# Two attention blocks on eight cores: the weights' folding of the first block split and put first, that of the second moved into step 0, with the vectors' transfer first and a third scores buffer in step 0

## The chip, the cores and the metric

The kernel runs on the eight NeuronCores of one Trainium2 chip. Each core computes four of the 32 images, without any exchange with the others. The metric is the device time of the slowest core in microseconds; the kernel before took 294.44 us, the median of three runs (294.41 to 294.74).

## What is computed

Two blocks of self-attention over an image of 128 channels and 32 x 32 = 1024 tokens, one after the other. Both are, with their own weights (the first has 32 groups, the second 8):

```python
xn = (x - mean) * rsqrt(var + 1e-5) * gamma + beta      # mean, var per group of channels
q, k, v = Wq @ xn + bq, Wk @ xn + bk, Wv @ xn + bv
attn = softmax(q.T @ k * 128 ** -0.5)                   # 1024 x 1024
out  = x + Wo @ (v @ attn.T) + bo
```

All in float32.

## The kernel before

**Folding.** Before any image is projected, the weights of each block `l` are folded on the chip (`setup`, L478 to L491): `Wq.T Wk` scaled becomes `g_t`, so that one projection `g = g_t @ xn` takes the place of q and k; `Wv`, `Wo` become the first 128 columns of `ext_t`, whose last two columns are `Wq.T bk` and give a term per row of the scores; three vectors of one column each are `g_bias`, `r_bias` and `b_out`. These are six matmuls of plain float32 (each is two passes of TensorE) into one PSUM bank: `setup_bank`, half of `ps_scores1` for block 0 and `ps_out` for block 1. ScalarE copies `g_t` high when all six are done (L388), VectorE makes the rest with five small operations (`setup_g`, L649 and L651, and `setup_rest`, L657 to L659).

**Precision.** Large products are made of a high and a low part of each operand: three matmuls of fp32r take the place of one (L496 to L498, and L559 to L562 for the scores). ScalarE makes the high part from PSUM, VectorE the low part as the difference.

**Work.** Eight works run one after another: four images through block 0, the same four through block 1. The front of a work `f` normalises the image (`statistics`, `spreads`, `variance`, GpSimd's `rstd`, `gain_and_shift`, `hn` and its high and low parts), and projects: `q0` and `q1` (the two halves of g), `v0`, `v1`, `v2` (three pieces of v). Step `a` has eight slots, one for each tile of 128 query tokens. In a slot TensorE makes the scores of a tile (six matmuls into one of two buffers `ps_scores`), VectorE its maxima with the row term added (L763), ScalarE the exponential (L434), VectorE the reciprocal of the sum; the division of a tile is ScalarE's or GpSimd's. TensorE transposes the quotients of the work in hand or of the one before (L593, into `ps_trans`), ScalarE and VectorE split them, and TensorE multiplies them with v into `ps_out`.

**Order.** Each engine's program is written out by hand as a queue, in order. The front of work 0 is a prologue, in this order on TensorE: 8 warming matmuls on the identity, group means, 2 warming, group variances, `setup(0)`, `setup(1)`, 3 warming, `q0`, `v0`. Where later projections stand is told by the tables `BEHIND_SCORES`, `BEHIND_TRANSPOSES` and `AT_END`: in step 0, `q1`, `v1`, `v2` of work 0 stand behind the scores of tiles 0, 1 and 2, the mean and the variance of work 1 at slots 2 and 3. In the first front `var`, `q0`, `v0`, `v1`, `v2` of work 0 use the halves of `ps_trans`, which is free until the first transposes in slot 6 of step 0. In step 0 the scores of tile `t` wait until the exponential of tile `t - 2` has read the buffer.

**Transfers.** SyncE's queue issues all: the two halves of image 0, the weights of block 0, the vectors (a column for each bias, gamma and beta, 128 x 12), image 1, the weights of block 1, images 2 and 3 (L313 to L320).

Of the kernel before, what the change touches and what calls it, by code (L numbers as in the profile page):

```python
# [18 lines left out]
F32 = mybir.dt.float32  # L19
# [27 lines left out]
MATRICES = ("q", "k", "v", "o_t")  # L47
VECTORS = ("gamma", "beta", "bq", "bk", "bv", "bo")


def start(f):
# [9 lines left out]
                 (0, 6): (1, "q0"), (0, 7): (1, "v0"), (1, 0): (1, "q1"), (1, 1): (1, "v1"), (1, 2): (1, "v2")}  # L61
BEHIND_TRANSPOSES = {}
# [31 lines left out]
def two_blocks(nc, x, weights, vectors, out):  # L94
    ctx = ExitStack()
    with ctx:
# [11 lines left out]
        w_raw = [sb(f"w_raw{l}", [P, len(MATRICES), C]) for l in (0, 1)]  # L108
# [52 lines left out]
        consts_made = sem("consts_made")  # L161
        setup_pe = sem("setup_pe")
# [36 lines left out]
        SETUP_ACT, SETUP_G, SETUP_DVE = 1, 2, 5  # L199
# [11 lines left out]
        def matrix(l, name):  # L211
            return w_raw[l][:, MATRICES.index(name), :]
# [6 lines left out]
        FIRST_BANK = {"var": 0, "q0": 1, "v0": 0, "v1": 1, "v2": 0}  # L219

        def trans_half(f, name):

            return FIRST_BANK.get(name) if f == 0 else None

        def bank(f, name):

            half = trans_half(f, name)
            return ps_front[:, :] if half is None else ps_trans[:, half * HALF:(half + 1) * HALF]

        def emptied_before(f, name):  # L230

            return max([i + 1 for i in range(use(f, name)) if trans_half(*ORDER[i]) == trans_half(f, name)], default=0)
# [56 lines left out]
        def setup_bank(l):  # L289

            return ps_scores[1][:, HALF:N] if l == 0 else ps_out[:, :]
# [19 lines left out]
        def _(sp):  # L311
# [3 lines left out]
            sp.dma_start(w_raw[0][:, :, :], weights[0]).then_inc(weights_loaded[0], 16)  # L315
            sp.dma_start(column[:, :], vectors).then_inc(vectors_loaded, 16)
            sp.dma_start(image[1][:, :], images[1]).then_inc(image_loaded[1], 16)
            sp.dma_start(w_raw[1][:, :, :], weights[1]).then_inc(weights_loaded[1], 16)
# [15 lines left out]
        def _(pool):  # L334
# [49 lines left out]
        def _(act):  # L384
            def setup(l):

                act.wait_ge(setup_pe, l + 1)
                act.activation(g_t[l][HIGH][:, :], setup_bank(l)[:, 0:C], ACT.Copy, scale=SCALE).then_inc(setup_act, 1)  # L388
# [39 lines left out]
            def exponentials(n, a, parity, tile):  # L428
# [5 lines left out]
                act.activation(probs[parity][:, tile, :], ps_scores[tile % 2][:, :], ACT.Exp, scale=-1.0,  # L434
# [9 lines left out]
            def step(a, parity, before, now, after):  # L444
                for slot in range(TILES):
# [25 lines left out]
        def _(pe):  # L471
# [5 lines left out]
            def setup(l):  # L477
# [10 lines left out]
                pe.matmul(bank_[:, biases:biases + 1], matrix(l, "k"), vector(l, "bq"), start=True, stop=True)  # L488
                pe.matmul(bank_[:, biases + 1:biases + 2], vector(l, "bq").broadcast_to([P, P]), vector(l, "bk"),
                          start=True, stop=True)  # L490
                pe.matmul(bank_[:, biases + 2:biases + 3], matrix(l, "o_t"), vector(l, "bv"),  # L491
# [40 lines left out]
            def front(f, parity, work):  # L532
                pe.wait_ge(consts_made, IDENTITY_MADE)
                warm(8)
# [5 lines left out]
                setup(1)  # L540
# [325 lines left out]
```

## Time and profile before

| what | value |
|---|---|
| runs | 294.41, 294.44, 294.74 us |
| profiled execution, span of the slowest core (4) | 292.3 us |
| spans of the eight cores | 290.3 to 292.3 us |
| TensorE (PE) busy | 279.4 us, 96% |
| VectorE (DVE) busy | 235.8 us, 81% |
| ScalarE (ACT) busy | 215.3 us, 74% |
| GpSimd (POOL) busy | 75.6 us, 26% |

The profiled execution is one execution of the same program; its own time is known as its span, from the first to the last instruction on the slowest core. The median of the runs is 2.1 us above that span. Busy shares are averages over the whole span; the first 20 us, in which the weights and the first image arrive and are prepared, differ from the rest.

### The profile page before, as it was taken

The page shows a single profiled execution, that of the slowest core. Times are in us where ns is not written, and L with a number is a line of the kernel's source. Part 1 is how long each engine was busy: PE and PEld are TensorE (multiplying, and loading weights), DVE is VectorE, ACT ScalarE, POOL GpSimd, SP SyncE. Part 2 cuts the span into 40 slices and gives each one's busy share as a digit, 9 for nine tenths or more (in the row PEclk, how much of TensorE's full clock was granted, in tenths as well). Part 3 has the DMA queues.
Part 4 walks back from the last instruction along what each step waited for, and adds up shares of the span by engine and source line. Part 5 has one row for each costly group of instructions (what it writes and reads, how often), then busy time and mean ns, then how long its engine had stood idle before and what let it go on. Part 6 is the DMA issues. An engine that isn't in the chain of part 4 may idle for free.

```text
span 292.3 us, 4345 instructions; the slowest of 8 cores (290.3 to 292.3 us)
## 1 busy us (share of the span) xinstructions
PE 279.4 (96%) x1538; PEld 235.1 (80%) x1538; DVE 235.8 (81%) x514; ACT 215.3 (74%) x355; POOL 75.6 (26%) x45
## 2 busy tenths in 40 slices
PE   6898789999999999999999999999999999999995
PEld 5876567788888888888888888888888888888883
DVE  2568948889889897989889887989889887787663
ACT  1227878788976897788876897778876898777841
POOL 3004430263004330263004330163004330343000
PEclk9579999999999999999999999999999999999999
DMA  6500000000000000000000000000100010000100
GB/s 160 200 2 1 0 0 0 3 0 0 2 1 0 2 0 0 2 0 4 0 0 0 2 0 0 2 1 3 72 1 2 0 49 23 3 0 0 74 36 36
DMA packets 1893, 5.00 MB, mean 17 GB/s; under 512 B 336, under 2 KB 336, under 8 KB 1872
## 3 DMA queue, kind: packets, MB, share of 16 engines
q1 hardware_dynamic: 1872, 4.73, 5.0%
q8 instruction: 12, 0.20, 0.3%
q14 instruction: 9, 0.07, 0.1%
HBM read 2.63 MB, written 2.10 MB: 16 GB/s over the span
## 4 chain that ended last, share of the span: by engine, by line
PE 84%; DVE 7%; ACT 4%; DMA 2%; issue 1%; SPq 0%; DVEq 0%
PE ps_trans L593 16%; PE ps_out L496 10%; PE ps_out L498 10%; PE ps_out L497 10%; PE ps_scores L559 9%; PE ps_scores L560 9%; PE ps_scores L562 8%; PE ps_front L525 4%; DVE ps_scores L763 3%; DMA column<-in_vectors 2%; ACT probs L434 2%; PE ps_scores L593 1%; DVE probs_t_low L780 1%; ACT probs L441 1%; PE ps_front L498 1%
## 5 line engine op out<-in xcount | busy, mean ns | idle before, releaser
L365 POOL TENSOR_SCALAR probs<-probs,inv_sum 128x1024 f32<-128x1024 f32 x24 | 68.6, 2856 | 89.1 <-DVE inv_sum L771 89.1
L780 DVE TENSOR_TENSOR probs_t_low<-ps_trans,probs_t_high 128x512 fp32r<-128x512 f32 x120 | 77.1, 684 | 11.3 <-ACT probs_t_high L425 10.4
L425 ACT ACTIVATE probs_t_high<-ps_trans 128x512 fp32r<-128x512 f32 x120 | 64.9, 594 | 25.8 <-PE ps_trans L593 23.7
L763 DVE CUSTOM_DVE_ANT_0 ps_scores<-ps_scores,row_term 128x1024 f32<-128x1024 f32 x64 | 78.4, 1225 | 5.0 <-PE ps_scores L562 3.6
L434 ACT ACTIVATE probs<-ps_scores,neg_max 128x1024 f32<-128x1024 f32 x64 | 71.6, 1119 | 9.5 <-DVE neg_max L763 9.3
L593 PE MATMUL ps_trans<-identity,probs 128*128 128x128 f32 x480 | 62.6, 273 | 2.0 <-DVE probs_t_low L780 2.0
L593 PEld LDWEIGHTS ps_trans<-identity,probs 128*128 128x128 f32 x480 | 55.5, 140 | 9.5 <-DVE probs_t_low L780 2.9
L496 PE MATMUL ps_out<-probs_t_high,v_high 128*128 128x512 f32 x128 | 55.9, 437 | 0.0
L559 PE MATMUL ps_scores<-hn_s_high,g_high 128*128 128x512 f32 x128 | 52.6, 411 | 1.7 <-ACT probs L434 1.4
L498 PE MATMUL ps_out<-probs_t_high,v_low 128*128 128x512 f32 x128 | 50.4, 393 | 0.0
L560 PE MATMUL ps_scores<-hn_s_low,g_high 128*128 128x512 f32 x128 | 50.3, 393 | 0.0
L497 PE MATMUL ps_out<-probs_t_low,v_high 128*128 128x512 f32 x128 | 50.2, 392 | 0.0
L441 ACT ACTIVATE probs<-probs,inv_sum 128x1024 f32<-128x1024 f32 x40 | 45.8, 1145 | 0.8 <-DVE inv_sum L771 0.8
L562 PE MATMUL ps_scores<-hn_s_high,g_low 128*128 128x512 f32 x128 | 39.7, 391 | 0.0
L359 POOL TENSOR_TENSOR rstd<-var_eps,minus_half 128x1 f32<-128x1 f32 x8 | 4.5, 567 | 104.3 <-DVE var_eps L688 104.3
L559 PEld LDWEIGHTS ps_scores<-hn_s_high,g_high 128*128 128x128 f32 x128 | 24.2, 189 | 7.4 <-ACT probs L434 2.4
L498 PEld LDWEIGHTS ps_out<-probs_t_high,v_low 128*128 128x128 f32 x128 | 24.0, 188 | 5.7
L562 PEld LDWEIGHTS ps_scores<-hn_s_high,g_low 128*128 128x128 f32 x128 | 24.0, 188 | 5.4
L560 PEld LDWEIGHTS ps_scores<-hn_s_low,g_high 128*128 128x128 f32 x128 | 24.2, 189 | 4.4
L496 PEld LDWEIGHTS ps_out<-probs_t_high,v_high 128*128 128x128 f32 x128 | 24.2, 189 | 3.7 <-DVE probs_t_low L780 0.5
L497 PEld LDWEIGHTS ps_out<-probs_t_low,v_high 128*128 128x128 f32 x128 | 24.3, 190 | 2.9
L405 ACT ACTIVATE v_high<-ps_front 128x384 fp32r<-128x384 f32 (+1 forms) x21 | 9.6, 456 | 13.5 <-PE ps_front L525 12.8
(104 smaller groups left out, 264.3 us busy)
## 6 DMA issues: line engine op xcount, KB each, us to landing
image<-in_x SPq DMA_DIRECT2D x3, 512.0 KB, 8.5
out<-result SPq DMA_DIRECT2D x3, 512.0 KB, 2.6
image<-in_x SPq DMA_DIRECT2D x2, 256.0 KB, 3.0
w_raw<-in_weights SPq DMA_DIRECT2D x2, 256.0 KB, 6.7
out<-result SPq DMA_DIRECT2D x2, 256.0 KB, 2.0
column<-in_vectors SPq DMA_DIRECT2D x1, 6.0 KB, 5.9
```

The lines of the kernel that those rows point to most:

```text
L365: pool.tensor_scalar(probs[parity][:, tile, :], probs[parity][:, tile, :], inv_sum[parity][:, tile:tile + 1], None, ALU.mult).then_inc(poo ...
L425: act.activation(probs_t[slot % 2][HIGH][:, part], trans_banks(slot, now)[:, part], ACT.Copy) \
L434: act.activation(probs[parity][:, tile, :], ps_scores[tile % 2][:, :], ACT.Exp, scale=-1.0, bias=neg_max[parity][:, tile:tile + 1], accum_ ...
L496: pe.matmul(ps, stationary[HIGH], moving[HIGH], start=start, stop=False)
L497: pe.matmul(ps, stationary[HIGH], moving[LOW], start=False, stop=False)
L498: return pe.matmul(ps, stationary[LOW], moving[HIGH], start=False, stop=stop)
L559: pe.matmul(ps, queries[HIGH], hn_split[parity][HIGH][:, keys], start=True, stop=False)
L560: pe.matmul(ps, queries[HIGH], hn_split[parity][LOW][:, keys], start=False, stop=False)
L562: mm = pe.matmul(ps, queries[LOW], hn_split[parity][HIGH][:, keys], start=False, stop=True)
L593: mm = pe.transpose(trans_banks(slot, now)[:, at:at + P], probs[parity][:, 4 * half + j, key:key + P], identity[:, :])
L763: dve.tensor_tensor_reduce(out=ps_scores[tile % 2][:, :], in0=ps_scores[tile % 2][:, :], in1=row_term[parity][:, tile:tile + 1].broadcast_ ...
L780: dve.tensor_tensor(low_part[:, part], trans_banks(slot, now)[:, part], high_part[:, part].bitcast(F32), ALU.subtract).then_inc(trans_empt ...
```

## The change

- The vectors are fetched by a transfer that ScalarE's queue issues as its first instruction, not by SyncE's fourth.
- `w_raw` has two more columns ahead of each matrix. GpSimd copies `bk` into those of the k matrix, so that one matmul of 130 columns makes `Wq.T Wk` and `Wq.T bk`. The folding is five matmuls. The first two (`g_t` with two columns for `ext_t`, and `g_bias`) give a signal of their own, on which ScalarE's copy starts; they have their own bank for block 0.
- `setup(1)` moves from the prologue into slot 3 of step 0 on TensorE, ScalarE and VectorE.
- On VectorE, `setup_rest(0)` stands behind both halves of `hn` low. Warming matmuls are 9, 2 and 2.
- `var`, `v0` and `v1` of work 0 use the output bank, `q0` and `v2` use `ps_front`. `ps_trans` is a third buffer for the scores of tiles 0 to 5 of step 0 (it holds tiles 2 and 5), so that in those slots the scores wait for an exponential three tiles back.

```diff
+SECOND_SETUP = (0, 3)
-        w_raw = [sb(f"w_raw{l}", [P, len(MATRICES), C]) for l in (0, 1)]
+        w_raw = [sb(f"w_raw{l}", [P, len(MATRICES), PAD + C]) for l in (0, 1)]
...
-        FIRST_BANK = {"var": 0, "q0": 1, "v0": 0, "v1": 1, "v2": 0}
+        IN_OUTPUT_BANK = ("var", "v0", "v1")
...
+        def scores_banks(a, tile):
+            return [*ps_scores, ps_trans][tile % 3] if a == 0 and tile < 6 else ps_scores[tile % 2]
+
+        def exp_before_scores(a, tile):
+            return max(tile - 2, 0) if a == 0 and tile < 6 else tile - 2 if a == 0 else 8 * a + tile - 1
...
-            sp.dma_start(column[:, :], vectors).then_inc(vectors_loaded, 16)
...
+            pool.wait_ge(vectors_loaded, 16)
+            for l in (0, 1):
+                pool.tensor_scalar(w_raw[l][:, MATRICES.index("k"), 0:PAD], vector(l, "bk").broadcast_to([P, PAD]), 1.0, None, ALU.mult) \
+                    .then_inc(bk_placed, 1)
...
+            act.dma_start(column[:, :], vectors).then_inc(vectors_loaded, 16)
...
-                pe.wait_ge(vectors_loaded, 16)
-                bank_ = setup_bank(l)
-                biases = C + EXT
-                pe.matmul(bank_[:, 0:C], matrix(l, "q"), matrix(l, "k"), start=True, stop=True)
-                pe.matmul(bank_[:, C:2 * C], matrix(l, "v"), matrix(l, "o_t"), start=True, stop=True)
-                pe.matmul(bank_[:, 2 * C:biases], matrix(l, "q"), vector(l, "bk").broadcast_to([P, EXT - C]),
+                pe.wait_ge(bk_placed, l + 1)
+                if l == 1:
+
+                    pe.wait_ge(front_emptied, use(0, "v1") + 1)
+                scores_, rest = setup_banks(l)
+                pe.matmul(scores_[:, 0:PAD + C], matrix(l, "q"), bk_and_k(l), start=True, stop=True)
+                pe.matmul(scores_[:, PAD + C:PAD + C + 1], matrix(l, "k"), vector(l, "bq"),
+                          start=True, stop=True).then_inc(setup_pe, 1)
+                pe.matmul(rest[:, 0:C], matrix(l, "v"), matrix(l, "o_t"), start=True, stop=True)
...
-                warm(8)
+                warm(9)
...
                 setup(0)
-                setup(1)
-                warm(3)
+                warm(2)
...
                 if a == 0 and slot == 6:
-                    pe.wait_ge(front_emptied, use(0, "v2") + 1)
+
+                    pe.wait_ge(exp_done, 6)
...
                     make(BEHIND_SCORES.get((a, slot)))
+                    if (a, slot) == SECOND_SETUP:
+                        setup(1)
...
                 low_hn(f, 0)
-                setup_rest(0)
                 normalised(f, work.source, 1)
                 low_hn(f, 1)
-                setup_g(1)
-                setup_rest(1)
+                setup_rest(0)
...
+                    if (a, slot) == SECOND_SETUP:
+                        setup_g(1)
+                        setup_rest(1)
```

On TensorE in the prologue (`ps_scores` is block 0's folding bank, `ps_out` block 1's; L475 is a warming matmul) there stands before, from block 0's third folding matmul to the first of q0:

```order
L486 MATMUL ps_scores<-column,w_raw 128x2
L488 MATMUL ps_scores<-column,w_raw 128x1
L489 MATMUL ps_scores<-column 128x1
L491 MATMUL ps_scores<-column,w_raw 128x1
L484 MATMUL ps_out<-w_raw 128x128 [waits vectors_loaded,weights_loaded1]
L485 MATMUL ps_out<-w_raw 128x128
L486 MATMUL ps_out<-column,w_raw 128x2
L488 MATMUL ps_out<-column,w_raw 128x1
L489 MATMUL ps_out<-column 128x1
L491 MATMUL ps_out<-column,w_raw 128x1
L475 MATMUL ps_scores<-identity 128x128 x3
L496 MATMUL ps_trans<-hn_s_high,g_t_high 128x512 [waits hn_low_ready,setup_dve]
```

and now, from the variance matmul to q0's last:

```order
L547 MATMUL ps_out<-spread,averager 128x1 [waits stats_chain]
L522 MATMUL ps_scores<-w_raw 128x130 [waits bk_placed,weights_loaded0]
L523 MATMUL ps_scores<-column,w_raw 128x1
L525 MATMUL ps_scores<-w_raw 128x128
L526 MATMUL ps_scores<-column 128x1
L528 MATMUL ps_scores<-column,w_raw 128x1
L511 MATMUL ps_scores<-identity 128x128 x2
L533 MATMUL ps_front<-hn_s_high,g_t_high 128x512 [waits front_emptied,hn_low_ready,setup_dve]
L534 MATMUL ps_front<-hn_s_low,g_t_high 128x512
L535 MATMUL ps_front<-hn_s_high,g_t_low 128x512
```

Block 1's six matmuls are gone from here, and block 0's first two, with the two columns of `bk` in the first, stand ahead of the three that only `ext_t`, `r_bias` and `b_out` need.

On TensorE in step 0, from v1 to the scores of tile 3, before:

```order
L525 MATMUL ps_trans<-ext_t,hn 128x130 [waits front_emptied,hn_low_ready]
L525 MATMUL ps_trans<-ext_t,hn 128x130 x2
L559 MATMUL ps_scores<-hn_s_high,g_high 128x512 [waits exp_done]
L560 MATMUL ps_scores<-hn_s_low,g_high 128x512
L559 MATMUL ps_scores<-hn_s_high,g_high 128x512
L560 MATMUL ps_scores<-hn_s_low,g_high 128x512
L562 MATMUL ps_scores<-hn_s_high,g_low 128x512 x2
L525 MATMUL ps_trans<-ext_t,hn 128x130 [waits front_emptied,hn_low_ready]
L525 MATMUL ps_trans<-ext_t,hn 128x130
L510 MATMUL ps_front<-mean_var,averager 128x1 [waits front_emptied,stats_chain]
L559 MATMUL ps_scores<-hn_s_high,g_high 128x512 [waits exp_done]
```

and now:

```order
L562 MATMUL ps_out<-ext_t,hn 128x130 [waits front_emptied,hn_low_ready]
L562 MATMUL ps_out<-ext_t,hn 128x130 x2
L595 MATMUL ps_trans<-hn_s_high,g_high 128x512
L596 MATMUL ps_trans<-hn_s_low,g_high 128x512
L595 MATMUL ps_trans<-hn_s_high,g_high 128x512
L596 MATMUL ps_trans<-hn_s_low,g_high 128x512
L598 MATMUL ps_trans<-hn_s_high,g_low 128x512 x2
L562 MATMUL ps_front<-ext_t,hn 128x130 [waits front_emptied,hn_low_ready]
L562 MATMUL ps_front<-ext_t,hn 128x130
L547 MATMUL ps_front<-mean_var,averager 128x1 [waits front_emptied,stats_chain]
L595 MATMUL ps_scores<-hn_s_high,g_high 128x512 [waits exp_done]
```

The scores of tile 2 go to `ps_trans` and no longer wait for an exponential.

On VectorE in step 0, around the maxima of tile 3 (the first row of each), before:

```order
L763 ISA ps_scores,neg_max<-ps_scores,row_term 128x1024 [waits row_term_ready,scores_ready]
L763 ISA neg_max 128x1
L771 RECIPROCAL inv_sum<-row_sum 128x1 [waits exp_done]
L688 TENSOR_SCALAR var_eps<-ps_front 128x1 [waits front_filled,front_emptied]
L763 ISA ps_scores,neg_max<-ps_scores,row_term 128x1024 [waits stats_chain,row_term_ready,scores_ready]
```

and now:

```order
L804 ISA ps_scores,neg_max<-ps_scores,row_term 128x1024 [waits row_term_ready,scores_ready]
L804 ISA neg_max 128x1
L812 RECIPROCAL inv_sum<-row_sum 128x1 [waits exp_done]
L688 SCALAR_TENSOR_TENSOR g_t_low<-ps_out,g_t_high 128x128 [waits setup_act]
L691 TENSOR_SCALAR g_bias<-ps_out 128x1
L693 COPY ext_t<-ps_out 128x2
L699 COPY ext_t<-ps_out 128x128 [waits setup_pe]
L700 COPY r_bias<-ps_out 128x1
L701 TENSOR_TENSOR b_out<-ps_out,column 128x1
L730 TENSOR_SCALAR var_eps<-ps_front 128x1 [waits front_filled,front_emptied]
L804 ISA ps_scores,neg_max<-ps_scores,row_term 128x1024 [waits stats_chain,row_term_ready,scores_ready]
```

Six small operations of block 1's folding stand between the reciprocal and the variance.

## Rows read from the trace of the kernel before

**Rows 1.** The spans and mean granted clocks of four of the cores.

```profile
core 1: 290.3 us, clock 0.988
core 2: 291.9 us, clock 0.999
...
core 4: 292.3 us, clock 0.981
...
core 6: 292.2 us, clock 0.988
```

**Rows 2.** Core 4 by stretch: length, busy PE, PEld, DVE, ACT, POOL; granted clock.

```profile
14.00:18.00 4.00, 3.67 (x15) 3.08 (x13) 1.60 (x7) 0.98 (x2) 0.00 (x0) 0.50 0.00 0
...
52.00:84.00 32.00, 31.49 (x176) 26.25 (x175) 27.39 (x62) 25.16 (x42) 9.11 (x4) 1.00 0.01 1
```

**Rows 3.** The chain that ended last, core 4: start us, us, what.

```profile
2.17 5.93 DMA column<-in_vectors
...
10.93 0.75 PE ps_out L484 x2
...
13.60 1.49 PE ps_scores L475 x6
15.09 0.43 PE ps_trans L496
...
28.14 0.23 PE ps_scores L560
```

**Rows 4.** Timeline of core 4, the head: start us, us, engine, line, operation.

```profile
7.19 0.57 POOL L359 TENSOR_TENSOR rstd<-var_eps,minus_half 128x1 f32<-128x1 f32 x1 [3.58 <-DVE var_eps L688]
...
8.24 0.77 PE L484 MATMUL ps_scores<-w_raw 128*128 128x128 f32 x2 [1.40 <-DMA column<-in_vectors]
...
10.97 0.28 ACT L388 ACTIVATE g_t_high<-ps_scores 128x128 fp32r<-128x128 f32 x1 [8.90 <-PE ps_scores L491]
...
11.14 1.50 ACT L395 ACTIVATE hn_s_high<-image,shift,gain 128x512 fp32r<-128x512 f32 x2
...
12.05 0.69 DVE L714 TENSOR_TENSOR hn_s_low<-hn,hn_s_high 128x512 fp32r<-128x512 f32 x1 [0.42 <-ACT hn_s_high L395]
...
13.00 0.54 DVE L706 TENSOR_SCALAR hn<-image,gain,shift 128x512 f32<-128x512 f32 x1
...
14.18 0.28 DVE L649 SCALAR_TENSOR_TENSOR g_t_low<-ps_out,g_t_high 128x128 fp32r<-128x128 f32 x1
...
14.71 0.15 DVE L659 TENSOR_TENSOR b_out<-ps_out,column 128x1 f32<-128x1 f32 x1
...
14.74 0.77 PE L496 MATMUL ps_trans<-hn_s_high,g_t_high 128*128 128x512 f32 x1
...
18.01 0.67 PE L559 MATMUL ps_scores<-hn_s_high,g_high 128*128 128x512 f32 x1 [0.34 <-DVE g_low L736]
```

**Rows 5.** Timelines of core 1, core 2 (gain and first scores matmul) and core 6.

```profile
15.98 0.80 PE L559 MATMUL ps_scores<-hn_s_high,g_high 128*128 128x512 f32 x1 [0.34 <-DVE g_low L736]
...
9.04 0.16 DVE L697 TENSOR_TENSOR gain<-rstd,column 128x1 f32<-128x1 f32 x1 [0.76 <-POOL rstd L359]
...
17.54 0.70 PE L559 MATMUL ps_scores<-hn_s_high,g_high 128*128 128x512 f32 x1 [0.34 <-DVE g_low L736]
...
18.19 0.50 PE L559 MATMUL ps_scores<-hn_s_high,g_high 128*128 128x512 f32 x1 [0.95 <-DVE g_low L736]
```

**Rows 6.** Timeline of core 4, step 0: maxima of tiles 1, 2, 4 and v2's copy.

```profile
22.22 1.22 DVE L763 CUSTOM_DVE_ANT_0 ps_scores<-ps_scores,row_term 128x1024 f32<-128x1024 f32 x1
...
24.70 1.23 DVE L763 CUSTOM_DVE_ANT_0 ps_scores<-ps_scores,row_term 128x1024 f32<-128x1024 f32 x1 [0.60 <-PE ps_scores L562]
...
25.67 0.37 ACT L405 ACTIVATE v_high<-ps_trans 128x256 fp32r<-128x256 f32 x1
...
29.33 1.23 DVE L763 CUSTOM_DVE_ANT_0 ps_scores<-ps_scores,row_term 128x1024 f32<-128x1024 f32 x1 [0.70 <-PE ps_scores L562]
```

**Rows 7.** Tile view of w_raw on core 4: its two transfers, issue to landing.

```profile
DMA to landing us min/median/max: 5.7/6.7/7.7
```

More of the change, by code:

```diff
@@ L47 @@
 MATRICES = ("q", "k", "v", "o_t")
+PAD = 2
 VECTORS = ("gamma", "beta", "bq", "bk", "bv", "bo")
@@ L211, in matrix, with bk_and_k, in_output_bank @@
         def matrix(l, name):
-            return w_raw[l][:, MATRICES.index(name), :]
+            return w_raw[l][:, MATRICES.index(name), PAD:PAD + C]
+        def bk_and_k(l):
+            return w_raw[l][:, MATRICES.index("k"), :]
         def use(f, name):
             return ORDER.index((f, name))
-        FIRST_BANK = {"var": 0, "q0": 1, "v0": 0, "v1": 1, "v2": 0}
-        def trans_half(f, name):
-            return FIRST_BANK.get(name) if f == 0 else None
+        IN_OUTPUT_BANK = ("var", "v0", "v1")
+        def in_output_bank(f, name):
+            return f == 0 and name in IN_OUTPUT_BANK
         def bank(f, name):
-            half = trans_half(f, name)
-            return ps_front[:, :] if half is None else ps_trans[:, half * HALF:(half + 1) * HALF]
+            return ps_out[:, :] if in_output_bank(f, name) else ps_front[:, :]
         def emptied_before(f, name):
-            return max([i + 1 for i in range(use(f, name)) if trans_half(*ORDER[i]) == trans_half(f, name)], default=0)
+            return max([i + 1 for i in range(use(f, name)) if in_output_bank(*ORDER[i]) == in_output_bank(f, name)],
+                       default=0)
+        def scores_banks(a, tile):
+            return [*ps_scores, ps_trans][tile % 3] if a == 0 and tile < 6 else ps_scores[tile % 2]
+        def exp_before_scores(a, tile):
+            return max(tile - 2, 0) if a == 0 and tile < 6 else tile - 2 if a == 0 else 8 * a + tile - 1
         def split_of(f, name):
@@ L287, in made_before, with setup_banks, setup_score_ready @@
             return item if item and item[1] != "mean" else None
-        def setup_bank(l):
-            return ps_scores[1][:, HALF:N] if l == 0 else ps_out[:, :]
+        def setup_banks(l):
+            return (ps_scores[1][:, 0:HALF], ps_scores[1][:, HALF:N]) if l == 0 else (ps_out[:, 0:PAD + C + 1], ps_out[:, PAD + C + 1:HALF])
+        def setup_score_ready(l):
+            return SETUP_PE * l + (1 if l == 0 else SETUP_PE)
         def act_divides(slot, a, parity, before, now):
@@ L550, in scores @@
                     pe.wait_ge(hn_low_ready, 2 * a + 2)
-                wait(pe, exp_done, n - 1)
+                wait(pe, exp_done, exp_before_scores(a, tile))
                 queries = part(g[parity], slice(tile * P, (tile + 1) * P))
@@ L556, in scores @@
                         keys = slice(half * HALF, (half + 1) * HALF)
-                        ps = ps_scores[tile % 2][:, keys]
+                        ps = scores_banks(a, tile)[:, keys]
                         if mine == HIGH:
@@ L762, in maxima @@
                 dve.wait_ge(row_term_ready, len(PIECES) * a + [tile in p for p in PIECES.values()].index(True) + 1)
-                dve.tensor_tensor_reduce(out=ps_scores[tile % 2][:, :], in0=ps_scores[tile % 2][:, :],
+                banks = scores_banks(a, tile)
+                dve.tensor_tensor_reduce(out=banks[:, :], in0=banks[:, :],
                                          in1=row_term[parity][:, tile:tile + 1].broadcast_to([P, N]), scale=-1.0,
@@ L812, in step @@
                         statistics(a + 1, after)
+                    if (a, slot) == SECOND_SETUP:
+                        setup_g(1)
+                        setup_rest(1)
                     if (a, slot) in BEHIND_SCORES:
```

41 lines of the change are left out of this document (22 added, 19 removed).

## The prediction

> **What bounds the kernel now.** I read four views, in this order: the spans and clocks of the cores, the busy time by stretch, the chain of waits over the first 20 us, and the timeline of that part on several cores.
>
> From 52 us on TensorE is the bound: it is busy 31.49 of 32 us between 52 and 84 us at a granted clock of 1.00, while VectorE has 27.39 and ScalarE 25.16 [rows 2]. What is saved there must be TensorE work, and the change takes none away: folding the weights (Wq with Wk, Wv with Wo) and the heads of the first image are once-only work. So only the head of the program counts, and how much of a shift in the head reaches the end.
>
> The cores answer that. The first scores matmul starts at 15.98, 17.54, 18.01 and 18.19 us on cores 1, 2, 4 and 6 [rows 4, 5], and their spans are 290.3, 291.9, 292.3 and 292.2 us [rows 1]. The difference is 274.3, 274.4, 274.3 and 274.0 us. A start 2 us earlier is an end 2 us earlier: nothing later takes it back. I call this start S; the time of the kernel is that of the latest S.
>
> What sets S on core 4 is the chain in [rows 3]: the vectors' transfer, issued fourth, until 8.10 us; folding of block 0 until 10.93; folding of block 1 from 10.93 to 13.60; then warming matmuls and q0. All this runs at the lower clock level (1.2 GHz): the granted clock between 14 and 18 us is 0.50 [rows 2], and a 512-column matmul takes 0.43 us there against 0.23 us at 28 us [rows 3]. From the first q0 matmul to S it is 18.01 - 14.74 = 3.27 us [rows 4].
>
> **The change, part by part**
>
> *Block 1's folding leaves the head, block 0's is split.* On TensorE 13.60 - 10.93 = 2.67 us go [rows 3]. ScalarE's first copy (g_t high) now waits for two matmuls and not six. With them gone, q0 no longer starts when TensorE gets to it, but when the first half of hn_low is there, so I follow the other chain. On core 2, the one whose statistics come last, gain starts at 9.04 us and not because of the vectors; its idle time ended with GpSimd's rstd [rows 5]. The steps after it, by core 4's spacings: shift is done at about 9.5 (0.4 after gain starts). ScalarE's hn_high starts then, since its g_t copy is out of the way: TensorE reaches the folding at about 7.9 on that core, two matmuls are 0.77 plus about 0.4 us, and the copy is 0.28 [rows 4], so about 9.4. hn_low starts 0.91 after hn_high (12.05 against 11.14) and takes 0.69 [rows 4]: 10.4 to 11.1. q0 starts at 11.15. VectorE meanwhile does hn's second half (0.54), hn_low's second (0.69, mostly overlapped at its start) and the rest of block 0's folding, three of the five small operations that for block 1 take from 14.18 to 14.86 [rows 4], about 0.4: v0 may start at 12.55. q0's three matmuls end at 12.45, v0's three tiles at 13.9, g_high and g_low follow as before, and S = 11.15 + 3.27 = 14.4.
>
> For core 4 the same gives: the weights' transfer, issued at 1.70, takes 5.7 us (the shorter of the two) [rows 7], so folding may start at 7.4; five of the former six matmuls and two warming pairs of three are 2.25 + 1.0 us, q0 at 10.65, S = 13.9. For core 6, whose gain comes 0.57 us before core 2's, 13.8 by hn_low and up to 14.3 by TensorE. The latest S goes from 18.19 to 14.4: **-3.8 us**.
>
> Bounds: the whole head could run at the full clock, then q0's three matmuls give back 3 x 0.2 = 0.6 more. At the other end only block 1's 2.67 us go.
>
> *The vectors first, from ScalarE's queue.* Their landing at 8.10 us is what TensorE and gain wait for on core 4 [rows 3, 4]. That wait (0.7 us there) is already in the sum, since I started at 7.4. In return 128 tiny rows now travel beside the first half of the first image. The nearest row is the same transfer behind the weights: it landed 0.70 us after them [rows 3, 7]. So the price is between 0 and 0.7 us on the image's landing; by issue order it ran last there and first here, so I take **+0.15**. GpSimd's two new copies of 2 columns stand before rstd. Its bounds are nothing and 1.14 us, twice the 0.57 of rstd; it sat idle 3.58 us before rstd [rows 4], so they hide unless the vectors land after about 7.19 - 1.14 = 6.0 us. Should the vectors' packets wait behind the image's and the weights' all the same, they would land only the 1.4 us earlier of their issue (2.17 against 0.8), at 6.7 us, and rstd would come 0.6 us late: -2.8 in all, which is a form of rival C below.
>
> The Trainium skill (DMA: Bandwidth & Descriptors, Issuing engines are not separate DMA queues) says that transfers started from another engine run on the same 16 DMA engines, interleave with the others, and save only the time of issue. By that rule the sum would be the -2.8; no row here has a transfer on ScalarE's queue to set against it.
>
> *Block 1's folding in slot 3 of step 0.* TensorE: ten passes, some 1.1 us at the full clock (five sixths of 2.67, halved), after the scores of tile 3 and before the variance matmul, which waits for VectorE in any case: free. ScalarE: one 0.28 us copy ahead of an exponential: free. VectorE: 0.8 us, six small operations, between the maxima of tiles 3 and 4. There it sat idle 0.70 us before tile 4's maxima, waiting for scores [rows 6], so 0.1 us plus the time of issue show: **+0.25**. Bounds: 0 to 0.8.
>
> *A third scores buffer (the transposes' banks, tiles 2 and 5).* TensorE no longer waits for the exponentials of tiles 0 and 3. VectorE then loses its 0.60 us wait before tile 2's maxima [rows 6]. But behind that stands the v2 copy on ScalarE (25.67 us, [rows 6]), which comes after two exponentials and a division, all tied to tile 0's maxima, and VectorE's row term waits for it. What TensorE gains there is given back 1 us later: **0**. Bounds: -1.3 (0.60 and 0.70 both gone) to 0; the first transposes of slot 6 now wait for the exponential of tile 5 rather than v2, which is ready about when they are reached (+0.3 at most). v0 and v1 in the output bank, free until slot 7: 0. The two columns of padding and the folded bias matmul: in the 2.25.
>
> Sum: -3.8 + 0.15 + 0.25 = **-3.4 us**. The profiled execution has a span of 292.3, so 288.9; the median of the runs shown is 294.44, 2.1 us above that span, and I take what lies around the span as unchanged: **291.0 us**. What a measurement of this kernel can tell from no change is about 0.2%, or 0.6 us.
>
> **Rivals**
>
> *A. The clock comes back late.* The head now has fewer matmuls and small pauses before q0 and v0. Should the lower level last through tile 1's scores, twelve scores matmuls and three of q1 take 0.20 us more each; tile 1's scores are ready at S + 6.5 and its maxima start then, not at S + 4.2 (22.22 - 18.01, [rows 6]): +2.3, so 293.3. Against it: on core 2 the first scores matmul still lasts 0.70 us and core 4's at 28 us are fast [rows 3, 5]; the engine had then done q0 and v0 in a row, and these stay. The Trainium skill (TensorE: Matmul & The Clock Gate, The HAM clock gate) has the lower level as the default, which activity lifts; in that reading the removed folding was itself warming work, and this rival follows.
>
> *B. The third buffer pays.* If ScalarE's chain is a little looser than I read it, both of VectorE's waits go: -1.3, so 289.7.
>
> *C. The split brings nothing.* S is then moved by block 1's folding alone: -2.67 + 0.4, so 292.2. It needs q0 to wait for something I have not seen, such as the image's landing put back by 0.7 us by the vectors, and that on the latest core.
>
> *D. Slower: TensorE at the lower level for all of step 0.* From S to the last scores of the step it has 48 scores and 6 q matmuls, 5 v tiles, 8 transposes and the folding: at 0.43 us a matmul or v tile and half of that for a transpose, 20.6 + 2.6 + 2.2 + 1.7 + 2.2 = 29.3 us, against 8 x 2.3 = 18.5 in VectorE's rhythm now (24.70 to 29.33 for two tiles, [rows 6]). With -3.8 for the head that is +7, or 301. It decides once the lower level lasts beyond tile 3, where the cover of VectorE's work is gone. For it: TensorE pauses in step 0. Against: it pauses there now, and a 512-column matmul at 28 us still takes 0.23 [rows 3].
>
> **How the numbers follow.** Forecast 0.64 (own range 290.4 to 291.7); A 0.10; B 0.12; C 0.10; D 0.02; that the change is worth nothing for a reason not seen 0.02. The range 290.0 to 292.7 holds the forecast, C, most of B and the milder half of A. Faster by over 0.2%: 0.95, within 0.2%: 0.03, slower: 0.02.
>
> **What would show it.** Right: the first scores matmul at 13.5 to 14.5 us on all cores; ScalarE's first copy near 9 us, hn_high right behind it; q0 released by hn_low and not by TensorE's queue; no wait for the vectors; end minus S still 274 to 275 us; VectorE without idle time before tile 4's maxima, but waiting for v2's copy before the row term. Wrong: S above 15.5; rstd waiting for GpSimd's copies; a granted clock of 0.5 beyond S + 2; end minus S moved by over 1 us either way, which would mean that step 0 was mis-sized.

## The result: slower by 0.5%, where 1.2% faster was forecast

The changed kernel takes 295.85 us (median of four runs, 295.54 to 296.18), the kernel before 294.51 us (four runs, 294.41 to 294.74). The ratio is 1.005, with a 95% interval from 1.0038 to 1.0062. The forecast was 291.0 us, range 290.0 to 292.7. In some executions, of the kernel before too, the cores of a die run some 20 us or more longer at a lower clock; these are left out of every time below, and where a profile is of such an execution (e10_slot6_third) only its other six cores are read.

The spans of the changed kernel's profiled execution, beside which [rows 1] stand:

```profile
core 0: 290.6 us, clock 1.000
core 1: 292.8 us, clock 0.994
...
core 3: 294.4 us, clock 0.982
core 4: 293.3 us, clock 0.983
...
core 6: 292.0 us, clock 0.988
```

Before, four cores lay between 290.3 and 292.3 us [rows 1]; now it is 290.6 to 294.4. The head did most of what was forecast. The first scores matmul (S) of core 3, the slowest, from its timeline, with the chain ahead of it:

```profile
9.20 0.28 ACT L422 ACTIVATE g_t_high<-ps_scores 128x128 fp32r<-128x128 f32 x1 [6.69 <-PE ps_scores L523]
9.34 0.16 DVE L739 TENSOR_TENSOR gain<-rstd,column 128x1 f32<-128x1 f32 x1 [0.76 <-POOL rstd L390]
...
9.79 1.52 ACT L430 ACTIVATE hn_s_high<-image,shift,gain 128x512 fp32r<-128x512 f32 x2 [0.31 <-DVE shift L741]
...
11.51 0.77 PE L533 MATMUL ps_front<-hn_s_high,g_t_high 128*128 128x512 f32 x1
...
14.77 0.50 PE L595 MATMUL ps_scores<-hn_s_high,g_high 128*128 128x512 f32 x1 [0.18 <-DVE g_low L778]
```

hn_high now waits for shift and not for the folding, q0 starts 2.17 us after gain (forecast for core 2: 9.04 to 11.15, 2.11), and S comes 3.26 us after q0 (3.27 in [rows 4]). S was 15.98 to 18.19 us [rows 4, 5] and is 13.14 to 15.25 now. What failed lies behind S. The difference of span and S, 274.0 to 274.6 before on all eight cores (274.0 on core 3), is now:

```
core          0      1      2      3      4      5      6      7
S           14.12  15.25  13.32  14.77  13.97  14.72  13.14  13.88
span        290.6  292.8  290.8  294.4  293.3  292.0  292.0  291.0
difference  276.5  277.6  277.5  279.6  279.3  277.3  278.9  277.1
```

Behind S the cores lost 1.9 to 5.6 us, each against itself. On core 3 it was 5.6 us, where its head had gained 2.6; on core 0 it was 1.9 against 3.5, and that core ended 1.6 us earlier than before. The time is that of the slowest core, and there more was lost than gained. Where it went stands in step 0's timeline of core 3, after v2 of work 0 has been projected (TensorE is done with it at 21.0 us):

```profile
22.59 0.37 ACT L440 ACTIVATE v_high<-ps_front 128x256 fp32r<-128x256 f32 x1
...
23.13 0.41 DVE L773 TENSOR_TENSOR v_low<-ps_front,v_high 128x256 fp32r<-128x256 f32 x1
...
23.69 0.35 PE L547 MATMUL ps_front<-mean_var,averager 128*128 128x1 f32 x2 [2.69 <-DVE v_low L773]
...
23.90 0.48 PE L595 MATMUL ps_scores<-hn_s_high,g_high 128*128 128x512 f32 x1
...
25.14 1.06 PE L598 MATMUL ps_scores<-hn_s_high,g_low 128*128 128x512 f32 x2
...
26.23 1.23 DVE L804 CUSTOM_DVE_ANT_0 ps_scores<-ps_scores,row_term 128x1024 f32<-128x1024 f32 x1 [1.74 <-PE ps_scores L598]
```

One matmul of one column, the mean of work 1, made TensorE stand still for 2.69 us. It writes `ps_front`, and since the change v2 of work 0 lies in `ps_front` too, so the mean waits until VectorE has taken v2's low part. That waits for the high part, which ScalarE, busy with an exponential and a division, makes only at 22.59 us. Behind the mean in TensorE's queue stand the scores of tile 3. Their maxima start at S + 11.5 here. On core 3 of the kernel before (S = 17.38) the mean went without a wait, ahead of v2's copy, and the maxima started at S + 8.9:

```profile
23.93 0.28 PE L510 MATMUL ps_front<-mean_var,averager 128*128 128x1 f32 x2
24.68 0.37 ACT L405 ACTIVATE v_high<-ps_trans 128x256 fp32r<-128x256 f32 x1
...
26.29 1.23 DVE L763 CUSTOM_DVE_ANT_0 ps_scores<-ps_scores,row_term 128x1024 f32<-128x1024 f32 x1
```

The second half of the loss is the clock. By stretch, core 3 (slowest) and then core 0 (the only one whose clock never fell); columns are those of [rows 2]:

```profile
18.00:23.00 5.00, 2.99 (x19) 2.46 (x17) 4.23 (x12) 4.14 (x8) 0.56 (x1) 1.00 0.00 0
23.00:28.00 5.00, 4.31 (x19) 3.91 (x19) 2.26 (x8) 1.05 (x2) 2.30 (x1) 0.66 0.02 5
28.00:36.00 8.00, 6.19 (x21) 4.75 (x21) 5.41 (x18) 4.69 (x8) 3.34 (x2) 0.78 0.00 0
```

```profile
18.00:23.00 5.00, 2.65 (x17) 2.19 (x15) 4.12 (x11) 4.78 (x8) 1.22 (x1) 1.00 0.00 0
23.00:28.00 5.00, 4.97 (x29) 4.39 (x30) 2.89 (x14) 1.88 (x5) 2.20 (x2) 1.00 0.02 5
28.00:36.00 8.00, 5.43 (x28) 4.05 (x27) 7.33 (x16) 6.73 (x11) 4.13 (x2) 1.00 0.00 0
```

Both had the pause (TensorE busy 2.99 and 2.65 of 5 us). On core 3 it is followed by a granted clock of 0.66, TensorE busy 4.31 of 5 us with 19 matmuls where core 0 gets through 29, and VectorE and ScalarE have less to do (2.26 and 1.05 us of work against 2.89 and 1.88). Microsecond by microsecond the granted clock on core 3 is 0.50, the lower of the two levels (1.2 GHz), from 25 to 31 us. Core 3's difference is 3.1 us above core 0's. The other six lie between: on cores 4 and 6 the clock also fell right behind the pause, on cores 1, 2, 5 and 7 only later (0.72 between 32 and 38 us).

### The profile page after: what moved, and what is told of

It reads as the page before. It is cut to its first block, busy times and chain, and to the rows that moved or that the text cites. A ratio compares the mean times of both kernels' runs of the same rounds, so it can differ in the third digit from the quotient of the medians.

```text
span 294.4 us, 4341 instructions; the slowest of 8 cores (290.6 to 294.4 us)
## 1 busy us (share of the span) xinstructions
PE 282.3 (96%) x1534; PEld 237.9 (81%) x1534; DVE 235.4 (80%) x516; ACT 215.4 (73%) x355; POOL 76.1 (26%) x47
## 2 busy tenths in 40 slices
DMA packets 2661, 5.00 MB, mean 17 GB/s; under 512 B 336, under 2 KB 1360, under 8 KB 2640
## 4 chain that ended last, share of the span: by engine, by line
PE 85%; DVE 8%; ACT 4%; issue 1%; DMA 1%; DVEq 0%
PE ps_trans L630 16%; PE ps_out L533 10%; PE ps_out L535 10%; PE ps_out L534 10%; PE ps_scores L595 9%; PE ps_scores L598 9%; PE ps_scores L596 9%; PE ps_front L562 4%; DVE ps_scores L804 2%; ACT probs L468 2%; DMA image<-in_x 1%; DVE bn L709 1%; PE ps_front L533 1%; PE ps_scores L630 1%; DVE probs_t_low L821 1%
## 5 line engine op out<-in xcount | busy, mean ns | idle before, releaser
L821 DVE TENSOR_TENSOR probs_t_low<-ps_trans,probs_t_high 128x512 fp32r<-128x512 f32 x120 | 77.1, 684 | 11.5 <-ACT probs_t_high L459 10.7
L804 DVE CUSTOM_DVE_ANT_0 ps_scores<-ps_scores,row_term 128x1024 f32<-128x1024 f32 x62 | 75.9, 1225 | 7.4 <-PE ps_scores L598 6.2
L468 ACT ACTIVATE probs<-ps_scores,neg_max 128x1024 f32<-128x1024 f32 x62 | 69.4, 1119 | 10.3 <-DVE neg_max L804 10.0
L595 PE MATMUL ps_scores<-hn_s_high,g_high 128*128 128x512 f32 x124 | 51.6, 416 | 0.2 <-DVE g_low L778 0.2
L475 ACT ACTIVATE probs<-probs,inv_sum 128x1024 f32<-128x1024 f32 x40 | 45.8, 1145 | 0.8 <-DVE inv_sum L812 0.8
L440 ACT ACTIVATE v_high<-ps_front 128x384 fp32r<-128x384 f32 (+1 forms) x22 | 9.9, 452 | 14.0 <-PE ps_front L562 13.5
```

The lines of the kernel that those rows point to most:

```text
L468: act.activation(probs[parity][:, tile, :], scores_banks(a, tile)[:, :], ACT.Exp, scale=-1.0, bias=neg_max[parity][:, tile:tile + 1], accu ...
L595: pe.matmul(ps, queries[HIGH], hn_split[parity][HIGH][:, keys], start=True, stop=False)
L804: dve.tensor_tensor_reduce(out=banks[:, :], in0=banks[:, :], in1=row_term[parity][:, tile:tile + 1].broadcast_to([P, N]), scale=-1.0, scal ...
L821: dve.tensor_tensor(low_part[:, part], trans_banks(slot, now)[:, part], high_part[:, part].bitcast(F32), ALU.subtract).then_inc(trans_empt ...
```

## The experiments

All times below are medians, beside runs of the kernel before on the same chip: 294.37 us in the first four, 294.40 in the second four, 294.5 in the last three. "Difference" is the span minus S as above, over the eight cores of the profiled execution.

**1. v2 in the output bank** (`e1_v2_out`): the changed kernel, with the folding's wait moved along.

```diff
-        IN_OUTPUT_BANK = ("var", "v0", "v1")
+        IN_OUTPUT_BANK = ("var", "v0", "v1", "v2")
...
-                    pe.wait_ge(front_emptied, use(0, "v1") + 1)
+                    pe.wait_ge(front_emptied, use(0, "v2") + 1)
```

> Theory W (a wait by bank): the mean matmul of work 1 shares a bank with v2 of work 0 since the change, so it waits for v2's low part and the scores of tile 3 stand behind it. With v2 in the output bank it waits for q1 alone: the 2.7 us stall goes, end minus S falls from 276.5-279.6 to 274-275 us, time 291.0 to 292.2. Rival R1 (step 0 is longer because of the third scores buffer or of the folding on VectorE): end minus S stays above 276.5, time 294 to 296. Rival R2 (later landings in the head): the same, 295 or more.

292.49 us, ratio 0.9936 (0.992 to 0.9953); difference 275.2 to 275.6. The mean matmul on core 3 of this kernel stands right behind v2:

```profile
22.08 0.68 PE L562 MATMUL ps_out<-ext_t,hn 128*128 128x130 f32 x4
...
22.60 0.28 PE L547 MATMUL ps_front<-mean_var,averager 128*128 128x1 f32 x2
```

The wait is gone, and with it 3.4 us. The time is 0.3 above the range that W gave, and the difference 0.2 to 0.6 above its 275. Part of this is the edit's own: v2 now waits for v1's low part in the same bank (0.4 to 0.7 us on TensorE on four of the cores), and TensorE stands for another 0.2 us before the folding. Six cores also show a granted clock of 0.50 to 0.81 between 32 and 38 us.

**2. The banks of before** (`e2_old_banks`): the changed kernel with everything but the new banks: the two scores buffers and the projections in `ps_trans` as before.

```diff
-            return [*ps_scores, ps_trans][tile % 3] if a == 0 and tile < 6 else ps_scores[tile % 2]
+            return ps_scores[tile % 2]
...
-        IN_OUTPUT_BANK = ("var", "v0", "v1")
+        FIRST_BANK = {"var": 0, "q0": 1, "v0": 0, "v1": 1, "v2": 0}
...
-                    pe.wait_ge(exp_done, 6)
+                    pe.wait_ge(front_emptied, use(0, "v2") + 1)
```

> The changed kernel with the banks of before (no third scores buffer, v2 in the transposes' banks). W: 291.0 to 292.2, no more than 0.4 from e1_v2_out, since the third buffer is worth about nothing. R1 by the third buffer: the same, and e1_v2_out stays at 295. R1 by block 1's folding in slot 3, and R2: stays at 294.5 or more.

291.45 us, ratio 0.9905 (0.989 to 0.992); S 13.45 to 14.93, difference 274.7 to 275.7, the clock at 1.00 from 20 us on on all cores. It is inside the range, but 1.0 us below e1_v2_out, not 0.4: the "no more than 0.4" was missed. Folding in slot 3 and late landings cannot be what made the change slow; both are still in this kernel. Core 3 of it, the last two of the stretches shown above:

```profile
23.00:28.00 5.00, 4.62 (x27) 3.68 (x26) 4.60 (x22) 2.85 (x7) 3.42 (x2) 1.00 0.01 2
28.00:36.00 8.00, 6.15 (x32) 4.45 (x30) 6.36 (x13) 7.71 (x12) 5.17 (x2) 1.00 0.00 0
```

**3. The wait alone, in the kernel before** (`e3_before_v2_front`):

```diff
-        FIRST_BANK = {"var": 0, "q0": 1, "v0": 0, "v1": 1, "v2": 0}
+        FIRST_BANK = {"var": 0, "q0": 1, "v0": 0, "v1": 1}
```

> The kernel before with one edit: v2 of work 0 in the bank of the mean. W: the mean matmul waits for v2's low part here too, +1.0 to +3.5 us by the wait (tile 3's scores start at about S + 8.7 and not S + 7.1) and by the lower clock level it may bring: 295.5 to 298. R1 and R2: 294.4 to 294.8, no change.

296.65 us, ratio 1.0083 (1.0067 to 1.0099): 2.3 us slower by one entry of a table. Core 0 of it:

```profile
25.80 0.37 ACT L405 ACTIVATE v_high<-ps_front 128x256 fp32r<-128x256 f32 x1
...
26.34 0.42 DVE L731 TENSOR_TENSOR v_low<-ps_front,v_high 128x256 fp32r<-128x256 f32 x1
...
26.91 0.35 PE L510 MATMUL ps_front<-mean_var,averager 128*128 128x1 f32 x2 [1.68 <-DVE v_low L731]
...
29.77 1.23 DVE L763 CUSTOM_DVE_ANT_0 ps_scores<-ps_scores,row_term 128x1024 f32<-128x1024 f32 x1 [2.06 <-PE ps_scores L562]
```

The wait is 1.68 us here, 1.0 shorter than in the changed kernel: without a third buffer TensorE reaches the mean later. VectorE stands for 2.06 us before tile 3's maxima, and the clock fell right behind the wait on six of eight cores, where in the kernel before it fell on none. The wait costs 1.2 us even where it did not fall (difference 275.5 and 275.6 on cores 6 and 1), and 1.0 to 1.5 us more where it did (276.5 to 277.0).

**4. The vectors first, alone, in the kernel before** (`e4_before_vectors_first`):

```diff
-            sp.dma_start(column[:, :], vectors).then_inc(vectors_loaded, 16)
...
+            act.dma_start(column[:, :], vectors).then_inc(vectors_loaded, 16)
```

> The kernel before with the vectors' transfer from ScalarE's queue alone. My sum: between -0.5 and +0.15, 293.9 to 294.7. R2: the first image lands up to 1 us later and the time is 295 or more.

294.46 us, ratio 1.0004 (0.9994 to 1.0014): nothing, as the sum had it. In the profile no core waits for the vectors any more, but the first statistics start at 3.49 to 4.93 us, against 3.48 to 4.15 in the kernel before: on some cores the image lands later. That these two cancel is a reading of one profile, not a separate test.

**5. The wait kept, the pause filled** (`e5_filler`): the changed kernel with idle matmuls on TensorE before the mean.

```diff
                     make(BEHIND_SCORES.get((a, slot)))
+                    if (a, slot) == (0, 2):
+                        pe.wait_ge(front_emptied, use(0, "v1") + 1)
+                        for _ in range(10):
+                            pe.matmul(ps_out[:, 3 * EXT:3 * EXT + 112], identity[:, :], identity[:, 0:112], start=True,
+                                      stop=True)
```

> The changed kernel with ten idle 112-column matmuls on the identity, behind the release of v1 and ahead of the waiting mean matmul, so that TensorE is busy through most of the 2.7 us stall while the stall stays. If the lower clock level in step 0 comes from that stall: all cores at a granted clock of 1.00 from 20 us on, end minus S 276.0 to 276.8 as on core 0 of the changed kernel, time 293.5 to 294.6. If it does not: the clock falls all the same, 295.5 to 296.

293.73 us, ratio 0.9981 (0.9972 to 0.999): work that computes nothing makes the kernel 2.1 us faster than the change as it stands. Core 3 of it:

```profile
20.87 2.38 PE L670 MATMUL ps_out<-identity 128*128 128x112 f32 x20
...
23.15 0.35 PE L547 MATMUL ps_front<-mean_var,averager 128*128 128x1 f32 x2
...
25.03 1.23 DVE L809 CUSTOM_DVE_ANT_0 ps_scores<-ps_scores,row_term 128x1024 f32<-128x1024 f32 x1 [1.07 <-PE ps_scores L598]
```

```profile
18.00:23.00 5.00, 5.00 (x39) 4.67 (x37) 4.33 (x12) 4.79 (x8) 0.85 (x1) 1.00 0.00 0
23.00:28.00 5.00, 5.00 (x31) 4.38 (x30) 2.78 (x15) 2.00 (x5) 2.57 (x2) 1.00 0.02 5
28.00:36.00 8.00, 5.43 (x22) 4.26 (x21) 7.31 (x16) 6.02 (x9) 4.01 (x2) 0.79 0.00 0
```

The mean still goes at S + 9.0, as in the changed kernel (23.69 - 14.77 = 8.9), but the clock stays at 1.00 up to 28 us on all cores. Between 32 and 38 us it falls on seven of them, so "1.00 from 20 us on" was missed, and the difference is 277.0 to 277.8 instead of 276.0 to 276.8. So the fall right after the pause comes from TensorE's idleness in it and not from the wait as such: with the pause filled, all ten runs are faster than the four of the change, and no core of the profile shows that fall. The later, shorter fall is not tied to it, since e1_v2_out has it without a pause.

**6. The vectors third** (`e6_vectors_third`): e2_old_banks, with the vectors on SyncE's queue ahead of the weights.

```diff
-            act.dma_start(column[:, :], vectors).then_inc(vectors_loaded, 16)
...
+            sp.dma_start(column[:, :], vectors).then_inc(vectors_loaded, 16)
             sp.dma_start(w_raw[0][:, :, PAD:PAD + C], weights[0]).then_inc(weights_loaded[0], 16)
```

> e2_old_banks with the vectors' transfer on SyncE's queue behind the two halves of image 0 and ahead of the weights. Theory V (the vectors beside the image put its landing back on some cores): the first statistics start by 4.3 us on all cores (up to 5.3 with the vectors first), the latest S falls by 0.4 to 0.8, time 290.6 to 291.2. Rival: no change, 291.3 to 291.6, or 0.3 slower since the folding waits for GpSimd's copies.

291.12 us, ratio 0.9888 (0.9874 to 0.9901). The statistics start at 3.48 to 4.06 us on all cores (3.61 to 5.29 in e2_old_banks), the latest S is 14.46 instead of 14.93. In time it is 0.3 us, and the intervals of the two ratios overlap: the landing is shown, its price only about.

**7. Block 1's folding back in the head** (`e7_second_setup_in_front`): e2_old_banks with `setup(1)` behind `setup(0)` on TensorE and ScalarE, and behind `setup_rest(0)` on VectorE.

```diff
                 setup(0)
+                setup(1)
                 warm(2)
...
-                    if (a, slot) == SECOND_SETUP:
-                        setup(1)
```

> e2_old_banks with block 1's folding back in the head. My sum: S later by TensorE's 2.2 us of folding at the lower clock level plus its wait for block 1's weights, up to 3 us; end minus S back to 274.0-274.5: time 293.3 to 294.3. If the split alone made S earlier: 291.5 to 292.5.

293.58 us, ratio 0.9971 (0.9961 to 0.9981); S 15.52 to 17.04, difference 274.3 to 274.8. Moving the folding is worth 2.1 us, and the latest S is 2.1 us earlier (17.04 to 14.93).

**8. No split** (`e8_one_signal`): e2_old_banks, ScalarE's first copy behind all five folding matmuls.

```diff
-            return SETUP_PE * l + (1 if l == 0 else SETUP_PE)
+            return SETUP_PE * (l + 1)
```

> e2_old_banks with ScalarE's first copy waiting for all five folding matmuls of block 0. My sum: the copy ends 0.7 to 1.3 us later, of which up to 0.8 is covered by gain on the cores whose statistics are late: time 291.5 to 292.3. If the split is worth nothing: within 0.2 of 291.45.

292.61 us, ratio 0.9937 (0.9924 to 0.9949): the split is worth 1.2 us, somewhat above the range given. In the profile q0 starts 2.21 to 3.04 us after gain, and 2.21 on all cores of e2_old_banks; the latest S is the same in that one execution (14.95 against 14.93), so it shows the mechanism and up to 0.8 us, not the whole 1.2.

**9. The folding in slot 6** (`e9_slot6`): e6_vectors_third with block 1's folding where VectorE waits for the first transposes.

```diff
-SECOND_SETUP = (0, 3)
+SECOND_SETUP = (0, 6)
```

(On TensorE and ScalarE it goes ahead of q0 of work 1, on VectorE behind its low part.)

> e6_vectors_third with block 1's folding in slot 6 of step 0: on TensorE ahead of q0 of work 1, on VectorE behind its low part, where VectorE then waits some 2 us for the first transposes. My reading (in slot 3 it costs 0.4 us of tile 4's maxima): tile 4's maxima back to S + 11.3, end minus S back to 274.6 or so if ScalarE's 0.28 us copy is hidden: 290.6 to 290.9. If ScalarE is what bounds slot 6: 291.0 to 291.3, nothing gained.

291.06 us, ratio 0.988 (0.9866 to 0.9894); difference 274.4 to 275.4. Tile 4's maxima on core 4 of e2_old_banks (S = 14.06) and then of this kernel (S = 13.82):

```profile
25.74 1.23 DVE L802 CUSTOM_DVE_ANT_0 ps_scores<-ps_scores,row_term 128x1024 f32<-128x1024 f32 x1 [0.25 <-PE ps_scores L596]
```

```profile
25.29 1.23 DVE L801 CUSTOM_DVE_ANT_0 ps_scores<-ps_scores,row_term 128x1024 f32<-128x1024 f32 x1 [0.69 <-PE ps_scores L595]
```

S + 11.7 and S + 11.5: the wait of [rows 6] is back (0.69 us), and in slot 3 it was the folding that filled it. Not back is S + 11.3: already tile 0's maxima start 0.2 us later behind S than in the kernel before. In time nothing can be told from e6_vectors_third.

**10. A third buffer without the wait** (`e10_slot6_third`): e9_slot6 with the buffers of the change and v0, v1, v2 in the output bank.

> e9_slot6 with the third scores buffer (the transposes' banks) and v0, v1, v2 in the output bank, so that neither the mean nor the folding waits for v2. My sum: the third buffer is worth nothing, within 0.3 us of e9_slot6. Rival B of the prediction: 0.6 to 1.3 us faster than e9_slot6. Third reading (TensorE now pauses later and the clock falls between 32 and 38 us, as it did in e1_v2_out and e5_filler): 0.3 to 1.0 us slower.

290.71 us (290.57 to 290.74), ratio 0.987 (0.9854 to 0.9885), 0.35 below e9_slot6 with overlapping intervals. Neither the 0.6 to 1.3 us of rival B nor the loss of the third reading: about the 0.3 that the sum allowed. On core 0 (S = 14.60) tile 2's maxima start at S + 6.2 and tile 3's at S + 9.1; on core 4 of e9_slot6 it is S + 6.9 and S + 9.4. Between the two stands the row term, which waits for v2's copy:

```profile
20.82 1.22 DVE L803 CUSTOM_DVE_ANT_0 ps_trans<-ps_trans,row_term 128x1024 f32<-128x1024 f32 x1
...
22.89 0.22 DVE L770 TENSOR_SCALAR row_term<-ps_out,r_bias 128x2 f32<-128x2 f32 x1 [0.77 <-ACT v_high L439]
...
23.68 1.23 DVE L803 CUSTOM_DVE_ANT_0 ps_scores<-ps_scores,row_term 128x1024 f32<-128x1024 f32 x1
```

So half of the gain at tile 2 is given back one tile later, as the prediction had it. The difference is 274.1 to 274.8 on the six cores read, against 274.4 to 275.4 in e9_slot6. The clock did fall between 32 and 38 us, on core 0 to 0.73. It is the fastest version measured here, 3.8 us faster than the kernel before and 5.1 faster than the change as made.

**11. No padding** (`e11_no_padding`): e6_vectors_third with the weights' rows in one piece and the bias product as a matmul of its own.

```diff
-                pe.matmul(scores_[:, 0:PAD + C], matrix(l, "q"), bk_and_k(l), start=True, stop=True)
+                pe.matmul(scores_[:, PAD:PAD + C], matrix(l, "q"), matrix(l, "k"), start=True, stop=True)
+                pe.matmul(scores_[:, 0:PAD], matrix(l, "q"), vector(l, "bk").broadcast_to([P, PAD]), start=True, stop=True)
```

> e6_vectors_third without the two columns of padding: the weights' rows travel in one piece of 2 KB, not four of 512 bytes, GpSimd copies nothing, and the bias product is a matmul of its own ahead of the signal. If the small pieces cost landing time: weights land earlier by 0.3 us or more and the time is 290.6 to 291.0. If not: the extra matmul (0.1 to 0.2 us) alone, 291.1 to 291.4.

Runs of 291.24 to 291.85 us, median 291.50, ratio 0.9898 (0.9884 to 0.9912): not faster. The padding had turned each 2 KB row into four pieces, which the page of the changed kernel shows as 2661 packets, 1360 of them under 2 KB, against 1893 and 336 in the kernel before:

```profile
DMA packets 2661, 5.00 MB, mean 17 GB/s; under 512 B 336, under 2 KB 1360, under 8 KB 2640
```

I had not seen that when I predicted. It costs nothing that these runs can tell.

## Why the prediction was wrong, step by step

**The step that failed** is the sentence on the new banks: "v0 and v1 in the output bank, free until slot 7: 0", with the third buffer's "0. Bounds: -1.3 to 0". I priced each projection by whether its new bank was free when it was written, and asked of v2 only whether the transposes still had to wait for it. I never asked who writes `ps_front` next. It is the mean of work 1, one place behind v2 in TensorE's queue, with tile 3's scores behind it. The rows of the order in front of the prediction name the semaphore of that wait (`front_emptied`) before and after alike; its value, q1's release then and v2's now, is what changed. I had even worked out that v2's copy on ScalarE comes late and that VectorE's row term waits for it, and took it for a reason why the third buffer gains nothing. The same lateness is what the mean now waits for.

Measured: the wait and what it brings cost 295.85 - 292.49 = 3.4 us against e1_v2_out and 4.4 us against e2_old_banks, in different sessions whose runs of the kernel before differ by 0.1. Filling the pause takes 2.1 of it away (e5_filler), so about half is the clock that fell right behind the pause, and the other 1.3 to 2.3 us the wait with all else that differs. In the kernel before, the wait alone costs 2.3 us with its clock (e3_before_v2_front). Two of the signs that the prediction named for being wrong came: end minus S moved by more than 1 us, and the clock was at its lower level beyond S + 2.

**The head, -3.8 us.** The chain was right (q0 behind hn_low, 2.17 us after gain; S 3.26 us behind q0). Its size is 0.5 to 0.9 too large: the latest S went from 18.19 to 15.25 in the changed kernel and 14.93 in e2_old_banks, not 14.4. On three of the eight cores S lay between 13.5 and 14.5 as forecast. What is missing is the landing of the image, next: with the vectors third (e6_vectors_third) the latest S is 14.46. The parts, from e7_second_setup_in_front and e8_one_signal against e2_old_banks: the move 2.1 us, the split 1.2 us.

**The vectors first, +0.15.** Right as a sum for the kernel before (e4_before_vectors_first: +0.1, interval -0.2 to +0.4), too small for the latest core: its statistics start 0.9 us later (5.06 against 4.15), the eight cores' mean 0.3 us later. Nothing waited for GpSimd's copies; they take 0.42 us and start when the vectors land:

```profile
4.94 0.42 POOL L384 TENSOR_SCALAR w_raw<-column 128x2 f32<-128x2 f32 x2 [1.32 <-DMA column<-in_vectors]
```

They landed at about 4.9 us on core 3, where it was 7.5 before, and not at the 6.7 of the queue-behind form. Most of that is their place ahead of the weights: as SyncE's third transfer (e6_vectors_third) they land at 4.5 to 5.8 us, from ScalarE's queue (e2_old_banks) at 3.8 to 5.5, issued 0.9 us earlier, and behind the weights (the kernel before) at 6.0 to 8.1. The Trainium skill (DMA: Bandwidth & Descriptors, Issuing engines are not separate DMA queues) has transfers of all engines interleave on the same DMA engines, so that another engine saves only the time of issue. The trace agrees: against the third place on SyncE's queue, ScalarE's queue brought 0.3 to 0.7 us, for an issue 0.9 us earlier. The -2.8 that the prediction drew from that rule does not follow from it, since it took the vectors to stay behind the weights.

**Block 1's folding in slot 3, +0.25.** Tile 4's maxima came 0.4 us later relative to S than in the kernel before (11.7 against 11.3, e2_old_banks), but only 0.2 of it is the folding (11.5 with it in slot 6, e9_slot6), which is the size forecast. As time it could not be told from slot 6.

**The third buffer, 0.** Where it comes without the wait (e10_slot6_third) it gives 0.35 us, which the intervals do not set apart from nothing, for the reason given: the v2 copy on ScalarE.

**The rivals.** With the banks of before, the rest of the change gives 291.45 us, 0.45 above the forecast and inside its own range. A showed in it only in small: on cores 1 and 6, whose S was early, tile 0's scores still ran at the lower level (a granted clock of 0.50, matmuls 0.43 us apart), tile 1's maxima started at S + 5.0 and S + 4.9 and not at S + 4.4, and the difference is 275.6 and 275.7. B has no third buffer to show in there; with one (e10_slot6_third) it did not come. The range was said to hold most of B, but B's own 289.7 lies below its 290.0. D, the slower one, had half of the mechanism, TensorE at the lower level in step 0, and the point from which it decides (tile 3), but at my price of +7 it needed all of step 0, and I gave it 0.02, because I looked for a pause in the work as it was and not for a new wait. The clock came back within the step; it cost about 2 us. That a small chance stood on the slower side is no merit: the wait, the other half of the loss, was in none of the rivals. The Trainium skill (TensorE: Matmul & The Clock Gate, The HAM clock gate) has the throttled clock as the default, which activity releases. The trace agrees on core 3, with granted clocks of 0.66 and 0.78 behind a pause of 2.7 us, and so does e5_filler, whose idle matmuls keep it at 1.00 up to 28 us through the same wait; on five of the eight cores the clock stayed up right behind much the same pause.

## What to carry to other kernels

When a tile moves to another bank, list for both banks who writes next after it, and for each of those what stands behind it in its queue: the cost of a move is paid by the next writer, not by the one that moved. A wait's name in an order is not its value; compare the counts too. A stall of 2 to 3 us on TensorE can cost twice here, once as the wait and once as the slower clock after it, and cheap filler work tells the two apart.

## What was not expected of the hardware

- Much the same stall brought the lower clock right behind it on cores 3, 4 and 6 (2.69, 2.72 and 2.10 us of waiting; differences 278.9 to 279.6) and not on the other five (2.12 to 2.38 us; 276.5 to 277.6). In e3_before_v2_front it came behind waits of 1.7 us on six cores and not behind those of 1.9 and 2.0 us on the other two. The length of the wait does not decide it; what does is open.
- The record of the granted clock cannot be taken alone: on core 2 of the kernel before it says 1.00 from 14 to 16 us, while 512-column matmuls start 0.43 us apart, the spacing of the lower level. In step 0 record and spacing agree.
- 6 KB of vectors in rows of 48 bytes, started beside the first image, put its first statistics back by 0.9 us on the worst core (5.06 against 4.15), though they are 2% of the bytes of one image half. The latest core starts at 4.92 to 5.31 us in the profiles of all seven kernels with the vectors first, and at 4.03 to 4.40 in the four with them third.
- Cutting 512 KB of weights into 512-byte pieces (1024 packets of 512 bytes where there were 256 of 2 KB) changed no time that these runs can tell.
- Why the clock falls again between 32 and 38 us on most cores with a third buffer, and never with two, was not settled (four cores of the changed kernel, six of e1_v2_out, seven of e5_filler, three of the six read in e10_slot6_third). TensorE is less busy just before (1.4 to 2.3 of the 4 us from 28 us on in e1_v2_out, 2.4 to 3.0 in e2_old_banks), but cores 2 and 4 of e1_v2_out, with 1.6 and 1.4, kept their clock, so this alone does not decide it.
